# Smaller expert tiles with resident second weights, on-chip turns of the last attention sums, an unrolled bf16 threshold search, and tag work on another engine

## The chip, the cores and the metric

One core of a Trainium2 chip runs the whole program in one launch. The metric is the device time of that launch in microseconds: the median over several executions. Beside it there is one execution recorded by the hardware profiler. Five engines run their own instruction queues: TensorE (PE, with its weight loads as PEld), VectorE (DVE), ScalarE (ACT), GpSimd (POOL) and SyncE (SP, which issues DMAs). They meet only through semaphores.

## The reference

Two layers over 2048 tokens of width 128, in f32. Layer 0 mixes time and then sends each token to its two best of eight experts, beside one shared expert. Layer 1 is causal attention with 16 heads of 8, and then eight gated experts with a limited capacity.

```python
mod = (_silu(L0_c) @ L0_wmod).reshape(..., 6, 1, -1)        # shifts, scales and gates of the layer
x = x + ga * time_mix(layernorm(x) * (1 + ca) + sa)          # layer 0: a decayed running sum
h = layernorm(x) * (1 + cb) + sb
probs = softmax(h @ Wg + bg); scores, indices = top_k(probs, 2)
for e in range(8):                                            # expert e counts where a token chose it
    y = y + (gelu(h @ W1[e] + b1[e]) @ W2[e] + b2[e]) * gate[:, e:e + 1]
x = x + gb * (y + gelu(h @ Ws1 + bs1) @ Ws2 + bs2)
x = x + ga * causal_attention(layernorm(x) * (1 + ca) + sa)   # layer 1, 16 heads of 8
h = layernorm(x) * (1 + cb) + sb                              # then top 2 of 8 again, and each expert
x = x + gb * capacity_experts(h)                              # keeps its CAP = 320 highest weighted tokens
```

## The kernel before

The program is five stages, one behind the other, each a block of instruction lists for the five engines. `NT` = 2048 tokens are kept token-major in `x_tok` (128 partitions x 16 tiles x 128) and feature-major in `hT`; work over tokens goes in `NB` = 4 blocks of 512.

**`stage_mix`** does layer 0's mixing. `modulations` works out the shifts and gates; `out_weights` copies three gates, spread over 128 columns by TensorE, into `gate_rows` and gates the output weights `w_out` with the first. The rows of the second norm, `hn`, are stored to DRAM as `h_rows0`.

**`stage_gelu_moe`** is layer 0's expert stage. VectorE finds the two best experts of each token (`top2_vector`). Then each (token, expert) pair gets a slot: the slots of one expert are filled up to a multiple of `XW` = 256, so at most `XT` = 4096 / 256 + 7 = 23 tiles of 256 slots hold all pairs, whatever the routing. `w_row` says for each tile at which row of the weights in DRAM its expert begins. A slot map turns this around with TensorE: `in_chunk`, `in_part` (L605, one-hot rows) and `tagged` (row numbers and three bf16 parts of the gate, times `in_chunk`) are made on VectorE and GpSimd, and `rows_map` (L612) and `gates_map` (L621) multiply them; out come `from_row`, `to_row` and `gates` for each slot. GpSimd makes half of the row tags (L968) and all gate tags (L971). The shared expert runs beside this on TensorE (L742, L747, L753), and `add_shared` adds its blocks to `x_tok` (L893).

The tile loop then does for each tile `t`:
- GpSimd gathers the tile's rows from `h_rows0` with two indirect DMAs of 128 rows (L953), up to `XG` = 6 tiles deep, and scatters finished rows with two more (L959).
- SyncE loads `wx`, the tile's W1, W2 and biases (578 KB), into one of `XB` = 4 buffers, at the row that it reads from `w_row` into a register; it waits for the tile four back to be scaled.
- TensorE turns the rows (`turn_x`, L800), multiplies W1 (`hidden`, L809) and W2 (`back`, L820). Its order is `turn_x(t + 2)`, `hidden(t + 1)`, `back(t)`.
- ScalarE applies Gelu (L853). VectorE copies and shifts the turned rows (`copy_x`, L918), adds b2 (L927) and scales by the gates (L931) into one of three `y_rows`.

GpSimd's order in the loop is written out:

```python
for t in range(XG - 1):
    gather(t)
for t in range(XT):
    if t + XG - 1 < XT:
        gather(t + XG - 1)
    scatter(t)
```

**`stage_qkv`** adds the scattered rows, norms, and projects to q, k and v; v is projected with `wqkv[:, 2]` and gets its bias `bvB` (L1045, L1143).

**`stage_attention`** goes through 16 units, (head quad `i`, query block `g`), with `g` from 3 down to 0. TensorE makes scores (L1474), ScalarE their exponentials (L1620), and TensorE the products with v and with ones, into `o_acc` (L1493). An order of chunks, scores and products is planned ahead by `interleave`. After each unit ScalarE copies `o_acc` to `o_sb` (L1612), and SyncE stores it to `attn_sums` in DRAM, 4 DMAs of 18 KB. When the four units of a block are there, SyncE loads numerators and denominators back, VectorE takes the reciprocal of the denominators (L1581) and multiplies by it and by the gate (L1582), TensorE turns the result (L1507), and VectorE adds it to `x_tok` (L1586), norms (L1589 on) and so on to the router. For blocks 3, 2 and 1 TensorE's part (`finish`) lies inside the unit order; for block 0 it comes after the last unit.

**`stage_swiglu_moe`** must find for each expert the 320 highest weights. It searches the bits of a threshold in `ROUNDS` = 10 rounds of 3 bits, in a hardware loop: VectorE counts for 7 candidates how many weights reach each (L1868), TensorE sums the counts over the partitions of an expert (`total`, L1761, f32) and runs six further matmuls whose result is not used (`keep_busy`, L1766), and VectorE picks the bits (L1875 to L1881). Then come a slot map as above, with the gate tags on GpSimd (L1964), gathers (L1969), the expert loop (L1801, L1802, L1813) and scatters (L1976), and the sum into the output.

## Time and profile before

| | us |
|---|---|
| median of 3 runs | 925.39 (924.77 to 926.03) |
| the profiled execution | 926.29 |
| its span, first to last instruction | 924.5 |
| tile loop of the first experts | 137.6 to 246.8 |
| attention stage | 295.5 to 759 |
| threshold search | 768.7 to 806.2 |

The profile is of one execution. Times count from the first instruction of the span. "Busy" leaves out register, branch, semaphore and DMA-issuing instructions; "issue" is time in which an engine waited for nothing that the profile shows. PEclk is the share of full speed that TensorE's clock was granted. A line number is the line of the kernel, often that of a helper.

### The profile page before, as it was taken

To read this page: it belongs to the slowest core of one execution; us is meant where nothing else is said; L and a number is where in the kernel's file an instruction comes from. 1 tells how busy PE (TensorE), PEld (TensorE's weight loads), DVE (VectorE), ACT (ScalarE), POOL (GpSimd) and SP (SyncE) were. 2 spreads that over 40 slices of the span, in tenths; PEclk is the share of its full clock that TensorE was granted. 3 is DMA by queue.
4 is the path that set the end of the run, shared out by engine and by line. 5 is a ranking of instruction groups with operands and counts; after the bars stand their busy time and mean duration, and the time that the engine had idled before them with its cause. 6 is when DMAs were issued, how large, how long until landed. Compare 5 with 4: busy or idle time off the path is not lost. (4 is left out here: it accounts for less than half of the span.)

```text
span 924.5 us, 16124 instructions
## 1 busy us (share of the span) xinstructions
PE 711.5 (77%) x6326; PEld 351.0 (38%) x6326; DVE 594.3 (64%) x1093; ACT 426.2 (46%) x870; POOL 272.9 (30%) x346
## 2 busy tenths in 40 slices
PE   4857979787547569899999999999988614648991
PEld 2435569676533012222223332232333311225771
DVE  5696843323284988889888888787754147663342
ACT  2432305332225019788788888876667500001220
POOL 2573665777546900000000000000100000044742
PEclk9875979999969559999999999999989957657996
DMA  5000314555233950300000000010001032001314
GB/s 175 1 11 34 104 31 138 181 168 159 81 121 123 125 62 1 92 7 6 4 4 28 6 2 6 6 29 6 9 6 32 11 102 103 0 7 49 124 59 150
DMA packets 32522, 54.58 MB, mean 59 GB/s; under 512 B 8449, under 2 KB 16577, under 8 KB 32450
## 3 DMA queue, kind: packets, MB, share of 16 engines
q1 hardware_dynamic: 24034, 38.11, 13.2%
q0 software_dynamic: 7264, 13.38, 7.7%
q10 hardware_dynamic: 1152, 2.10, 0.6%
q8 instruction: 49, 0.80, 0.4%
q14 instruction: 23, 0.19, 0.1%
HBM read 41.57 MB, written 14.09 MB: 60 GB/s over the span
## 5 line engine op out<-in xcount | busy, mean ns | idle before, releaser
L1620 ACT ACTIVATE probs<-st 128x512 f32<-128x512 f32 (+3 forms) x640 | 306.0, 531 | 128.4 <-PE st L1474 103.2
L1561 DVE TENSOR_REDUCE chunk_max<-max 128x2 f32<-128x1024 f32 x192 | 224.2, 1218 | 19.9 <-PE max L1435 18.9
L1493 PE MATMUL o_acc<-probs,v_all 128*9 128x256 f32 (+3 forms) x2816 | 175.9, 339 | 8.6 <-ACT xc_s L1612 6.4
L1435 PE MATMUL max<-kop,qop 48*128 48x512 bf16 (+3 forms) x576 | 103.4, 377 | 29.4 <-DVE chunk_max L1561 19.0
L1474 PE MATMUL st<-qop,kop 51*128 51x512 bf16 (+3 forms) x576 | 103.6, 356 | 10.6 <-ACT probs L1620 7.0
L1649 POOL CAST max_parts<-neg_max 128x16 bf16<-128x16 f32 x16 | 3.3, 204 | 333.6 <-DVE neg_max L1572 333.6
L1493 PEld LDWEIGHTS o_acc<-probs,v_all 128*9 128x9 f32 x2816 | 46.4, 89 | 89.3 <-issue 43.0
L1840 ACT ACTIVATE act_g<-g_ps 128x320 f32<-128x320 f32 x32 | 14.0, 438 | 126.7 <-PE u_ps L1802 126.7
L1474 PEld LDWEIGHTS st<-qop,kop 51*128 51x128 bf16 x576 | 28.0, 93 | 102.1 <-ACT probs L1620 93.2
L1435 PEld LDWEIGHTS max<-kop,qop 48*128 48x128 bf16 x576 | 26.8, 95 | 91.7 <-DVE chunk_max L1561 46.0
L959 POOL DMA_INDIRECT y_two<-y_rows,to_row x46 | 45.5, 989 | 23.2 <-issue 13.1
L953 POOL DMA_INDIRECT x_rows<-h_rows,from_row x46 | 45.0, 977 | 17.5 <-issue 13.1
L853 ACT ACTIVATE sd_s<-hid,wx 128x256 f32<-128x256 f32 x48 | 20.5, 474 | 58.6 <-PE hid L809 58.6
L1558 DVE TENSOR_REDUCE chunk_max<-max 128x8 f32<-128x1024 f32 x32 | 38.9, 1225 | 12.6 <-PE max L1431 12.6
L809 PE MATMUL hid<-x_slots,wx 128*128 128x256 f32 x184 | 43.6, 380 | 0.5 <-issue 0.5
L1925 DVE TENSOR_TENSOR gated<-act_g,u_ps 128x320 f32<-128x320 f32 x32 | 15.6, 487 | 38.2 <-ACT act_g L1840 38.2
L809 PEld LDWEIGHTS hid<-x_slots,wx 128*128 128x128 f32 x184 | 33.2, 190 | 4.3 <-issue 0.7
L1563 DVE TENSOR_REDUCE chunk_max<-max 128x2 f32<-128x768 f32 x32 | 30.0, 952 | 7.1 <-PE max L1435 6.9
L853 ACT ACTIVATE hid_sb<-hid,wx 128x256 f32<-128x256 f32 x44 | 18.9, 474 | 29.8 <-PE hid L809 29.8
L1581 DVE RECIPROCAL hT<-hT 128x512 f32<-128x512 f32 x4 | 13.4, 3346 | 28.7 <-DMA hT<-attn_sums 28.7
L1976 POOL DMA_INDIRECT y_two<-y_rows,to_row x24 | 23.0, 959 | 28.9 <-DVE y_rows L1933 19.1
L1565 DVE TENSOR_REDUCE chunk_max<-max 128x4 f32<-128x512 f32 (+1 forms) x32 | 30.1, 950 | 1.0 <-PE max L1435 0.9
(310 smaller groups left out, 1107.7 us busy)
## 6 DMA issues: line engine op xcount, KB each, us to landing
wx<-in_wx SPq DMA_DIRECT2D x23, 578.0 KB, 4.1
qk_parts<-parts_sb SPq DMA_DIRECT2D x8, 384.0 KB, 2.5
qop<-qk_parts POOLq DMA_DIRECT2D x36, 64.0 KB, 7.6
h_rows<-hn SPq DMA_DIRECT2D x8, 256.0 KB, 2.4
xc_s<-y_two SPq DMA_DIRECT2D x8, 256.0 KB, 5.5
y_second<-y_two ACTq DMA_DIRECT2D x8, 256.0 KB, 6.0
y_two<-in_zeros SPq DMA_DIRECT2D x1, 2048.0 KB, 9.0
wgt<-in_wg SPq DMA_DIRECT2D x8, 256.0 KB, 2.8
```

The source lines that it names most:

```text
L809: pe.matmul(hid_ps[f][:, 0:XW], w[:, blk(f, 128)], x_slots[:, t % 3, :], start=True, stop=True).then_inc(hid_ready, 1)
L853: act.activation(hid[FC * p + f][:, 0:XW], hid_ps[f][:, 0:XW], ACT.Gelu, bias=w[:, F + FC * D + f:F + FC * D + f + 1]).then_inc(gelu_done, 1)
L953: pool.indirect_dma_start(x_rows[:, t % XG, c, :], None, A["h_rows0"], bass.IndirectOffsetOnAxis(M.from_row[:, 2 * t + c:2 * t + c + 1], 0 ...
L959: pool.indirect_dma_start(A["y_two0"], bass.IndirectOffsetOnAxis(M.to_row[:, 2 * t + c:2 * t + c + 1], 0), y_rows[:, t % 3, c, :], None).t ...
L1435: last = pe.matmul(bank[:, a, k * width:(k + 1) * width], S.qop[rows(a), 2 * i + p, blk(4 * g + r, 128)], S.kop[rows(a), 2 * i + p, TB * c ...
L1474: pe.matmul(banks[a][:, off:TB], S.kop[rows_max(a), 2 * i + p, blk(kt, 128)], S.qop[rows_max(a), 2 * i + p, TB * g + off:TB * (g + 1)], st ...
L1493: last = pe.matmul(o_ps[32 * j:32 * j + VW, start:stop], S.v_all[:, tile, QUAD * i + j, :], probs[:, s % NPROBS, j, start:stop], start=(fi ...
L1558: dve.tensor_reduce(own[:, :, 1, p, :].rearrange("q r a -> q a r"), bank[:, :, :].rearrange("q a (r w) -> q a r w", r=4), AX.X, ALU.max).t ...
L1561: dve.tensor_reduce(own[:, r, 2 + c, p, :], bank[:, :, :], AX.X, ALU.max).then_inc(chunk_done, 1)
L1563: dve.tensor_reduce(own[:, r, 0, p, :], bank[:, :, 0:width], AX.X, ALU.max).then_inc(chunk_done, 1)
L1565: dve.tensor_reduce(own[:, r, 0, :, :].rearrange("q p a -> q a p"), bank[:, :, 0:2 * width].rearrange("q a (p w) -> q a p w", p=2), AX.X, ...
L1620: act.activation(probs[:, s % NPROBS, j, off:TB], st_ps[n % 3][:, off:TB], ACT.Exp, scale=DK ** -0.5).then_inc(st_free, 1)
```

## The change

1. **Tiles of the first experts.** `XW` goes from 256 to 128, so `XT` = 39 tiles; `XG` goes to 8. A tile is one gather, one scatter, one transpose, four hidden matmuls of 128 columns and four for the result. W1 with b1 (`w1`, 516 columns) is loaded for each tile, still four buffers; its load waits for the Gelu of the tile four back. W2 and b2 of all eight experts are loaded once into `w2` at the start of the stage; TensorE and VectorE read the tile's expert number from `expert_of` into a register and address `w2` with it.
2. **Tag work.** In both expert stages all tags are made on VectorE, the gate tags behind `rows_from_map`; the shared expert's additions follow, and TensorE does its fourth block before the gate map. GpSimd multiplies the v weights and bias by layer 1's attention gate instead, in the first expert stage; `out_weights` makes that gate's row.
3. **Attention.** The last query block's four units are not stored. After each, TensorE turns `o_sb` (`turn_unit`), and VectorE divides and adds per unit.
4. **Threshold search.** The ten rounds are written out, counts are bf16, `total` multiplies bf16 ones, and `keep_busy` runs five.

```diff
-XW = 256
+XW = 128
-XG = 6
-NCHUNK = 2 * XT
-WX = F + FC * D + FC + D
+XG = 8
+NCHUNK = XT
+WA = F + FC
+WX = WA + FC * D + D
...
             def out_weights():
                 dve.wait_ge(mod_mm, 3)
-                link(dve.tensor_copy(S.gate_rows[:, :, :], mod_ps[:, 128:512].rearrange("p (g d) -> p g d", g=3)))
+                link(dve.tensor_copy(S.gate_rows[:, 3, :], logits_ps[:, 128:256]))
+                link(dve.tensor_copy(S.gate_rows[:, 0:3, :], mod_ps[:, 128:512].rearrange("p (g d) -> p g d", g=3)))
...
+def tag_gates(dve, M, done):
+    for s in range(3):
+        dve.tensor_tensor(M.tagged[:, :, 2 + s, :], M.in_chunk[:, :, :], M.wide(M.gate_tags[:, s, :]), ALU.mult).then_inc(done, 1)
...
         def _(sp):
-            sp.wait_ge(w_row_ready, 1)
+            for e in range(E):
+                sp.dma_start(w2[:, e, :], A["wx0"][blk(e, 128), WA:WX]).then_inc(w2_in, 16)
+            sp.wait_ge(w_row_ready, 2)
             for t in range(XT):
                 if t >= XB:
-                    sp.wait_ge(y_scaled, t - XB + 1)
+                    sp.wait_ge(gelu_done, FC * (NB + t - XB + 1))
                 row = sp.value_load(w_row[0:1, t:t + 1], min_val=0, max_val=(E - 1) * 128)
-                sp.dma_start(wx[t % XB][:, :], A["wx0"][bass.ds(row, 128), :]).then_inc(wx_in[t % XB], 16)
+                sp.dma_start(w1[t % XB][:, :], A["wx0"][bass.ds(row, 128), 0:WA]).then_inc(w1_in[t % XB], 16)
...
+            def expert(t):
+                return pe.value_load(expert_of[0:1, t:t + 1], min_val=0, max_val=E - 1)
...
-                for c in range(2):
-                    for f in range(FC):
-                        last = pe.matmul(y_ps[p][:, blk(c, D)], hid[FC * p + f][:, blk(c, 128)],
-                                         wx[t % XB][:, F + f * D:F + (f + 1) * D], start=(f == 0), stop=(f == FC - 1))
+                for f in range(FC):
+                    last = pe.matmul(y_ps[p][:, 0:D], hid[FC * p + f][:, 0:XW],
+                                     w2[:, bass.ds(e, 1), blk(f, D)].rearrange("p e c -> p (e c)"),
+                                     start=(f == 0), stop=(f == FC - 1))
...
             for t in range(XT):
+                e = expert(t)
                 if t + 2 < XT:
                     turn_x(t + 2)
                 if t + 1 < XT:
                     hidden(t + 1)
-                back(t)
+                back(t, e)
...
             dve.wait_ge(mapped, 1)
             rows_from_map(dve, link, S, M, map_ps, rows_ready)
-            add_shared(2)
+            dve.wait_ge(gate_split, 4)
+            tag_gates(dve, M, gates_tagged)
+            for b in range(NB):
+                add_shared(b)
...
             def scale(t):
+                e = dve.value_load(expert_of[0:1, t:t + 1], min_val=0, max_val=E - 1)
                 dve.wait_ge(y_ready, t + 1)
...
+            def turn_unit(u):
+                i = UNITS[u][0]
+                pe.wait_ge(o_free, u + 1)
+                if i == NQ - 1:
+                    pe.wait_ge(S.x_ready, 3 * NB - 1)
+                for t in range(4):
+                    last = pe.matmul(unit_sums(i)[:, t, :, :].rearrange("p j c -> p (j c)"), o_sb[:, u % 2, blk(t, 128)],
+                                     S.ident.rearrange("p (j c) -> p j c", c=32)[:, :, 0:VW], start=True, stop=True)
+                last.then_inc(unit_turned, 1)
...
+                else:
+                    for i in range(NQ):
+                        dve.wait_ge(unit_turned, max(i + 1, NQ - 1))
+                        sums = unit_sums(i)
+                        link(dve.reciprocal(unit_inv[:, :, :], sums[:, :, :, DK]))
+                        link(dve.tensor_tensor(unit_out[:, :, :, :], sums[:, :, :, 0:DK],
+                                               unit_inv[:, :, :].unsqueeze(3).to_broadcast([128, 4, QUAD, DK]), ALU.mult))
+                        part = x[:, :, blk(i, QUAD * DK)].rearrange("p t (j d) -> p t j d", d=DK)
+                        last = dve.tensor_tensor(part, part, unit_out[:, :, :, :], ALU.add)
...
-            with pe.Fori(1, ROUNDS) as r:
-                keep_busy(6)
-                total(r * NCAND + NCAND, S.same_expert, NCAND)
+            for r in range(1, ROUNDS):
+                keep_busy(5)
+                total(r * NCAND + NCAND, same_expert, NCAND)
...
-            with dve.Fori(0, ROUNDS) as r:
-
+            for r in range(ROUNDS):
                 for j in range(NCAND):
                     dve.tensor_scalar(reach[:, j, :], w_t[:, :], cand[:, j:j + 1].bitcast(F32), None, ALU.is_ge, ALU.add,
                                       accum_out=count[:, j:j + 1]).then_inc(counted, 1)
```

## Rows read from the trace of the kernel before

**Rows 1.** The profile's first part: busy time of each engine over the span.
```profile
PE 711.5 (77%) x6326; PEld 351.0 (38%) x6326; DVE 594.3 (64%) x1093; ACT 426.2 (46%) x870; POOL 272.9 (30%) x346
```

**Rows 2.** Windows: us, busy time (count) of PE, PEld, DVE, ACT, POOL, PEclk, DMA share, GB/s.
```profile
137.60:246.80 109.20, 89.55 (x598) 81.53 (x598) 34.84 (x89) 39.38 (x92) 76.22 (x79) 1.00 0.51 151
...
230.00:240.00 10.00, 6.56 (x43) 5.81 (x42) 3.21 (x8) 3.20 (x8) 7.70 (x8) 1.00 0.56 161
```

**Rows 3.** Timeline, GpSimd's indirect transfers: first gather, first scatter, steady loop, last scatter.
```profile
123.92 1.23 POOL L953 DMA_INDIRECT x_rows<-h_rows,from_row  x1 [3.83 <-DVE to_row L631]
...
145.98 1.00 POOL L959 DMA_INDIRECT y_two<-y_rows,to_row  x1 [7.09 <-DVE y_rows L931]
...
200.27 0.99 POOL L953 DMA_INDIRECT x_rows<-h_rows,from_row  x1 [0.30 <-issue]
...
205.41 0.99 POOL L953 DMA_INDIRECT x_rows<-h_rows,from_row  x1 [0.30 <-issue]
...
250.32 0.97 POOL L959 DMA_INDIRECT y_two<-y_rows,to_row  x1 [0.30 <-issue]
```

**Rows 4.** Timeline, one tile on TensorE; then the weight load behind a scaled tile.
```profile
148.37 1.89 PE L809 MATMUL hid<-x_slots,wx 128*128 128x256 f32 x8
...
150.10 1.95 PE L820 MATMUL shared<-wx,sd_s 128*128 128x128 f32 x16
...
152.10 1.89 PE L809 MATMUL hid<-x_slots,wx 128*128 128x256 f32 x8
...
184.06 0.61 DVE L931 SCALAR_TENSOR_TENSOR y_rows<-y_tmp,gates,gate_rows 128x128 f32<-128x128 f32 x2
...
185.41 0.34 SPq L704 DMA_DIRECT2D wx<-in_wx  x1
```

**Rows 5.** Timeline, maps of the first experts and the shared expert beside them.
```profile
103.27 1.76 DVE L897 TENSOR_TENSOR in_chunk<-chunk_f,maps 128x736 bf16<-128x736 f32 x2
...
108.08 13.08 DVE L605 TENSOR_TENSOR in_part<-part_f,maps 128x1024 bf16<-128x1024 f32 x4
...
109.28 10.80 POOL L971 TENSOR_TENSOR tagged<-in_chunk,gate_tags 128x1472 bf16<-128x1472 bf16 x3
...
115.07 0.82 PE L612 MATMUL aside<-tagged,in_part 128*128 128x92 bf16 x16
...
123.95 6.16 PE L753 MATMUL shared<-w2g,sd_s 128*128 128x128 f32 x32
...
131.97 1.12 PE L747 MATMUL shared<-b2g,one_row 1*128 1x512 f32 x2
...
133.02 3.84 PE L753 MATMUL shared<-w2g,hid_sb 128*128 128x128 f32 x32
...
137.73 0.63 PE L800 MATMUL shared<-consts_s,x_rows 128*128 128x128 f32 x4 [0.87 <-DVE x_tok L893]
```

**Rows 6.** Timeline, maps of the second experts.
```profile
815.17 0.96 DVE L1904 TENSOR_TENSOR in_chunk<-chunk_f,maps 128x768 bf16<-128x768 f32 x1
...
825.29 0.50 PE L612 MATMUL g_ps<-tagged,in_part 128*128 128x48 bf16 x8 [0.63 <-DVE in_part L605]
...
826.42 0.50 PE L612 MATMUL g_ps<-tagged,in_part 128*128 128x48 bf16 x8 [0.64 <-DVE in_part L605]
```

**Rows 7.** Timeline, end of attention, and eight small f32 matmuls before it.
```profile
702.91 1.06 PE L1519 MATMUL max<-wr,hT 128*128 128x8 f32 x8
...
736.39 0.60 ACT L1612 ACTIVATE xc_s<-o_acc 128x512 f32<-128x512 f32 x1 [0.53 <-PE o_acc L1493]
...
750.33 0.87 DVE L1589 BATCH_NORM_STATS2 stats<-x_tok 128x6 f32<-128x128 f32 x4
```

**Rows 8.** Timeline, one round of the threshold search.
```profile
778.29 0.39 PE L1761 MATMUL t_ps<-count,consts_s 128*128 128x7 f32 x2 [1.67 <-DVE reach L1868]
...
779.94 0.35 DVE L1868 TENSOR_SCALAR_CACHE_REDUCE reach<-w_t,cand 128x128 f32<-128x128 f32 x1 [0.41 <-DVE thr L1881]
```

**Rows 9.** Timeline, VectorE's copy ahead of the first layer's output weights.
```profile
36.92 0.53 DVE L454 COPY gate_rows<-mod_ps 128x384 f32<-128x384 f32 x1
```

More of the change, by code:

```diff
@@ L305, in _ @@
                                  start=True, stop=True)
+            last = pe.matmul(logits_ps[:, 128:256], S.mod[:, 6 + GA:7 + GA].to_broadcast([128, 128]), S.ident, start=True, stop=True)
             last.then_inc(mod_mm, 1)
@@ L784, in _ @@
                 back_shared(2, u)
+            bias_shared(3)
+            for u in range(4):
+                back_shared(3, u)
             pe.wait_ge(gates_tagged, 3)
@@ L808, in hidden, with back @@
                     pe.wait_ge(gelu_done, FC * (NB + t - 1) + f + 1)
-                    pe.matmul(hid_ps[f][:, 0:XW], w[:, blk(f, 128)], x_slots[:, t % 3, :], start=True, stop=True).then_inc(hid_ready, 1)
-            def back(t):
+                    pe.matmul(hid_ps[f][:, 0:XW], w1[t % XB][:, blk(f, 128)], x_slots[:, t % 3, :],
+                              start=True, stop=True).then_inc(hid_ready, 1)
+            def back(t, e):
                 p = t % 2
@@ L1032, in _ @@
         def _(pe):
-            pe.wait_ge(S.qkv_in, 64)
+            pe.wait_ge(S.v_gated, 2)
             def project(b):
@@ L1214 @@
 TURN_AT = {u: n for n, u in TURNS.items()}
+UNIT_TURNS = {2 * FIRST_STEP[_u + 1] + 2: _u for _u in range(NU - NQ, NU - 1)}
 def chunk_columns(n):
@@ L1390, in _ @@
                     max_rows(u)
-                else:
+                elif UNITS[u][1]:
                     store(u)
@@ L1688, in stage_swiglu_moe @@
         rank = sb("rank", [128, 128])
-        count = sb("count", [128, NCAND])
+        count = sb("count", [128, NCAND], BF16)
+        ones_16 = sb("ones_16", [128, 2, 128], BF16)
         need = sb("need", [128, 1])
@@ L1959, in _ @@
         def _(pool):
+            pool.tensor_copy(ones_16[:, :, :], S.consts[:, 128:384].rearrange("p (k n) -> p k n", k=2)).then_inc(ones_ready, 1)
             pool.wait_ge(S.tops_ready, 1)
             split_gates(pool, R, M, gate_split)
-            pool.wait_ge(in_chunk_ready, 1)
-            for s in range(3):
-                pool.tensor_tensor(M.tagged[:, :, 2 + s, :], M.in_chunk[:, :, :], M.wide(M.gate_tags[:, s, :]), ALU.mult).then_inc(gates_tagged, 1)
             def gather(e):
```

215 lines of the change are left out of this document (106 added, 109 removed).

## The prediction

> **What bounds the kernel now.** I read the page's busy times first, then the windows by stage, then the timeline inside each stage the diff touches, asking each time which engine never waits. Over the whole span no engine is full: TensorE is busy 77%, VectorE 64%, GpSimd only 30% [rows 1]. An average over the span says little here, because the change touches four separate stretches with four different limits.
>
> The tile loop of the first experts, 137.6 to 246.8, has TensorE at the full granted clock and busy for 89.6 of 109.2 us, GpSimd 76.2 [rows 2]. GpSimd's share understates it. In the steady loop its indirect transfers follow each other with a fixed gap of 0.30 "issue" and nothing else: four (two gathers, two scatters, one tile) take 205.41 - 200.27 = 5.14 us, 1.285 each [rows 3]. TensorE alone would need 152.10 - 148.37 = 3.73 us per tile [rows 4]. So GpSimd's instruction count sets the loop. The first scatter starts at 145.98 after GpSimd idled 7.09 us for the first result, and 80 more starts bring the last one's end to 251.3: 80 x 1.285 = 102.8, plus 2.5 of waits at the tail, where only scatters remain and TensorE is the slower one.
>
> Before the loop VectorE sets the start: four `in_part` operations take 13.08 us while GpSimd multiplies tags for 10.80 us beside them [rows 5]. The same operation with GpSimd idle takes 826.42 - 825.29 = 1.13 us in the second stage [rows 6]. The tag work slows VectorE by a factor of nearly three.
>
> After attention, the last sums are copied at 736.39 and VectorE starts the statistics only at 750.33: 13.9 us, nearly all a round trip through DRAM and a 512-wide reciprocal [rows 7]. In the threshold search ten rounds on VectorE, with one wait on TensorE each, set everything [rows 8].
>
> **The change part by part.**
>
> *First layer.* One more copy of 128 columns out of PSUM, 0.53 for 384 columns [rows 9], so about 0.3 for 128, on the chain to the output weights: +0.3 (0 to +0.7 with the matmul that feeds it).
>
> *Maps of the first experts.* The tags cover 32 x 39 = 1248 elements. 768 took 0.96 with GpSimd idle [rows 6], so 1248 take about 1.5. `in_chunk` and two row tags: 4.5 from 103.3, then four `in_part` 4 x 1.13 = 4.5: ready at 112.3 in place of 121.2 [rows 5]. TensorE reaches its map matmuls only at 115.07 and needs 32 x 0.051 = 1.6 (16 took 0.82) [rows 5], so the map is done at 116.8, limited by TensorE now, in place of 122.0 (121.16 and 0.8 for the last matmuls). GpSimd's first gather [rows 3] moves by the same 5.2, from 123.92 to 118.7. The gates' tag work on VectorE, 3 x 1.5 = 4.5, now lies behind the row numbers (117.8), and `add_shared(0)` behind it: 122.9. The fourth block of the shared expert must wait for it (its PSUM bank), then takes 4.9 (131.97 to 136.86, bias and products): 127.8. The gate map's 32 wider matmuls, some 2.1: 129.9, in place of 137.73 for the first transpose of the loop [rows 5]. Bounds: if TensorE falls to half clock here as it did in the 32 matmuls at 123.95, 6.16 in place of 3.84 [rows 5], 2.3 is given back for each of two blocks.
>
> *First tile.* From the first transpose (137.73) to the first scatter (145.98) were 8.25 [rows 3, 5]. Two hidden layers and one product, about 1.9 each [rows 4], halve with half the columns: 5.35. The value load on TensorE adds up to 0.7 (below): first scatter at 136.0, 10.0 earlier. The eight gathers ahead of it end by 129.2, so they do not delay it.
>
> *The loop.* Transfers fall from 46 + 46 to 39 + 39. After the first scatter's start 31 gathers and 39 scatters are left, 70 x 1.285 = 90.0 in place of 102.8: -12.8. At the tail eight scatters stand alone; with y buffers three deep and TensorE ahead I take 1.1 of waits for 2.5: -1.4. The stage ends at 227.1: -24.2 in all.
>
> This needs TensorE to keep under 2.57 per tile. The old tile is 34 passes of 128 columns (two transposes, eight hidden passes twice as wide, sixteen products) in 3.73, 0.110 each [rows 4]; the new one has 1 + 8 + 8 = 17: 1.87. New is the register: a load from SBUF per tile, and addresses worked out from it for four matmuls. The nearest rows are SyncE's: the weight DMA whose row comes from a loaded register starts at 185.41, 0.74 after the scaled rows that release it (184.06 + 0.61) [rows 4]. On TensorE the cost lies between 0 (hidden behind queued passes) and 0.7 with the per-matmul addresses on top, for which no row exists; twice the load, 1.4, is my upper end. I take 0.35, half the load: 2.2 per tile, under GpSimd's 2.57. ScalarE (four activations of 0.3 to 0.4) and VectorE (a copy, an add, a scaling of 0.3 each, plus the load in the wait for TensorE) stay under 2.
>
> W1 is loaded 39 times, four tiles ahead, about 10 us before use, so nothing waits. All of W2 (2.6 MB) is asked for as the stage begins, over 30 us before its first use; the loop's mean was 151 GB/s [rows 2]. The three gated tag multiplications and gating V on GpSimd lie in its idle time before 118.
>
> *Attention.* For the last query group four f32 transposes per unit replace store, reload and the long reciprocal. Eight such passes took 1.06 [rows 7]. Three units are turned inside the loop, where the next products wait for the same copy; nearly the full 1.06 is added to a chain of TensorE and ScalarE, minus some 0.2 of slack: +2.6 (0 to +5.6, the upper end at half clock). After the last copy (736.99): turn 1.2, then reciprocal, product and sum on 128 x 128, 0.9 with the semaphore: 2.3 in place of 13.3, -11.0. Net -8.4.
>
> *Threshold search.* Unrolling takes away the loop's jump: VectorE sat 0.41 idle before each round [rows 8]; I take 0.38 of it. bf16 makes one pass of the count's two, 0.39 [rows 8], saving about 0.17. Ten rounds of 0.55 and three later counts: -6.0 (-4 if only the jump goes, -7.5).
>
> *Maps of the second experts.* `in_part` and tags free of GpSimd: from the end of `in_chunk` at 816.13 to the start of the last map matmuls at 826.42 were 10.3; 2 x 0.97 + 4 x 1.13 = 6.5 are left: -3.8 [rows 6]. The gate tags (2.9) now run while the gathers land, so they cost nothing; were that cover gone they would.
>
> **The sum.** +0.3 - 24.2 - 8.4 - 6.0 - 3.8 = -42.1. The profiled execution took 926.29 around its span of 924.5, and the median is 925.39; the same 42.1 off the median gives 883.3, and I say 884.
>
> **The rivals.**
>
> *TensorE becomes the loop's bound through the register.* For it: the load blocks an in-order sequencer, and four matmuls per tile need an address. Against: passes are queued ahead. At 2.9 per tile the stage ends at 135.0 + 38 x 2.9 + 1.8 = 247.0, 19.9 later than forecast: 904; at 2.7, 896. Range of the case 889 to 906.
>
> *The unit turns cost what they save.* If each turn also delays the exponentials behind it, 2.5 us for each of three in the loop and 1 more at the end: attention gains 3 in place of 8.4, 889.
>
> *The other side: TensorE's clock falls in the loop.* It was granted in full at 82% busy; the new loop asks 1.9 of 2.57 us, 74%, in shorter bursts. A half clock doubles 17 passes to 3.8 a tile: the stage ends at 135 + 38 x 3.9 + 2 = 285, 58 later than forecast, 942. The change turns slower once a tile takes more than (251.3 + 17.9 - 136.8) / 38 = 3.5 us. Against it: from 230 to 240, with 6.56 of 10 us busy, the full clock was kept [rows 2]. "TensorE: Matmul & The Clock Gate" of the Trainium skill ("Part 1: The HAM clock gate") ties the clock to how busy TensorE recently was, which is what would bring this case about.
>
> **How the numbers follow.** Forecast 0.60, the register 0.25, the turns 0.10, the clock 0.04, something that cancels all 0.01. The forecast's own bounds are 875 to 892 (attention -11.0 to -5.4, search -7.5 to -4, maps and start +5). With the turns inside it and most of the register case, 875 to 903 leaves out under 2 in 10. A measurement here tells 0.2%, 1.9 us, from no change; faster 0.95, same 0.01, slower 0.04.
>
> **What would show it.** Right: GpSimd's transfers 1.285 apart through the loop with "issue" alone before them, first gather near 118.6, first scatter near 136, last end near 227; `in_part` at 1.13; statistics of the last group 2 to 3 us after the last copy; rounds of 3.1. Wrong: scatters that wait for `y_rows` all through the loop, TensorE with 0.5 us or more of "issue" per tile (register), PEclk under 1.0 in the loop (clock), or TensorE waiting on weights.

## The result and the profile after

The changed kernel took 884.51 us (median of 4 runs, 882.54 to 885.76), the kernel before 925.71 beside it (924.77 to 927.71): ratio 0.955, 95% interval 0.9525 to 0.9576. The profiled execution took 882.54 around a span of 880.7, against 926.29 and 924.5.

Below are the page's busy line, one window over the tile loop (fields as in [rows 2]), and the timeline of GpSimd's indirect transfers: start, duration, what it is, and in brackets the idle time before it and what ended that. They answer to [rows 1 to 3].

```profile
PE 691.7 (79%) x6365; PEld 342.2 (39%) x6399; DVE 588.4 (67%) x1133; ACT 431.2 (49%) x934; POOL 240.1 (27%) x327
```

```profile
137.00:222.00 85.00, 70.22 (x590) 67.57 (x589) 33.20 (x104) 39.59 (x139) 63.60 (x65) 0.98 0.56 154
```

```profile
119.04 1.68 POOL L962 DMA_INDIRECT x_rows<-h_rows,from_row  x1 [22.65 <-DVE to_row L640]
121.03 2.16 POOL L962 DMA_INDIRECT x_rows<-h_rows,from_row  x1 [0.30 <-issue]
...
134.72 1.00 POOL L967 DMA_INDIRECT y_two<-y_rows,to_row  x1 [4.04 <-DVE y_rows L942]
136.02 0.97 POOL L962 DMA_INDIRECT x_rows<-h_rows,from_row  x1 [0.30 <-PE shared L810]
...
182.27 0.97 POOL L962 DMA_INDIRECT x_rows<-h_rows,from_row  x1 [0.30 <-issue]
183.54 0.99 POOL L967 DMA_INDIRECT y_two<-y_rows,to_row  x1 [0.30 <-issue]
...
222.51 0.97 POOL L967 DMA_INDIRECT y_two<-y_rows,to_row  x1 [1.04 <-DVE y_rows L942]
...
225.84 0.97 POOL L967 DMA_INDIRECT y_two<-y_rows,to_row  x1 [0.57 <-POOLq L656]
```

A gather and a scatter, which are one tile now, take 2.57 us, with a gap of 0.30 us before each as before: GpSimd still sets the loop, with 78 transfers in place of 92. The stage ends at 226.81 in place of 251.29. GpSimd stands idle at two places: 4.04 us ahead of the first scatter, and some 2.6 us in all (beyond the 0.30 each) ahead of four of the last scatters.

Next comes TensorE around the maps and at the loop's start, where GpSimd's queue does not yet hold it back; then VectorE's part of the maps. They answer to [rows 4, 5].

```profile
116.04 1.30 PE L621 MATMUL aside<-tagged,in_part 128*128 128x78 bf16 x32
...
129.41 0.39 PE L810 MATMUL shared<-consts_s,x_rows 128*128 128x128 f32 x2
...
137.36 0.27 PE L810 MATMUL shared<-consts_s,x_rows 128*128 128x128 f32 x1
...
139.26 0.27 PE L810 MATMUL shared<-consts_s,x_rows 128*128 128x128 f32 x1
```

```profile
107.41 4.63 DVE L614 TENSOR_TENSOR in_part<-part_f,maps 128x1024 bf16<-128x1024 f32 x4
117.39 0.20 DVE L637 TENSOR_SCALAR gates<-aside 128x39 f32<-128x39 f32 x1 [5.34 <-PE aside L621]
```

From one transpose to the next are 139.26 - 137.36 = 1.90 us with no gap: the register's load is not to be seen. The four `in_part` operations take 4.63 us in place of 13.08. Then VectorE waits 5.34 us, because TensorE works through the shared expert before it reaches the map products at 116.04.

The last four blocks show the end of attention [rows 7], one round of the search and the ten `reached` operations together [rows 8], and the second maps [rows 6].

```profile
716.13 0.60 ACT L1653 ACTIVATE xc_s<-o_acc 128x512 f32<-128x512 f32 x1 [0.53 <-PE o_acc L1506]
...
716.78 1.26 PE L1517 MATMUL max<-consts_s,xc_s 128*128 128x36 f32 x8 [0.72 <-ACT xc_s L1653]
...
719.08 0.87 DVE L1628 BATCH_NORM_STATS2 stats<-x_tok 128x6 f32<-128x128 f32 x4
```

```profile
748.25 0.19 PE L1802 MATMUL t_ps<-count,ones 128*128 128x7 bf16 x1 [0.57 <-DVE reach L1910]
...
748.47 0.17 DVE L1915 TENSOR_SCALAR_CACHE_REDUCE reached<-t_ps 128x7 f32<-128x7 f32 x1 [0.21 <-PE t_ps L1802]
...
749.14 0.35 DVE L1910 TENSOR_SCALAR_CACHE_REDUCE reach<-w_t,cand 128x128 f32<-128x128 f32 x1
```

```profile
L1915 DVE TENSOR_SCALAR_CACHE_REDUCE reached<-t_ps x10: 165/166/167, 739.7 to 765.9; 128x7 f32<-128x7 f32 x10
```

```profile
777.38 4.63 DVE L614 TENSOR_TENSOR in_part<-part_f,maps 128x1024 bf16<-128x1024 f32 x4
...
784.03 1.15 POOL L2009 DMA_INDIRECT x_rows<-h_rows,from_row  x1 [46.65 <-DVE to_row L640]
```

From the start of the last copy to the statistics are 2.95 us (13.94 before). The ten rounds are (765.9 - 739.7) / 9 = 2.91 us apart.

By stages, in us:

- from the start up to the last scatter: -24.5
- attention, from its first maximum product on TensorE to the statistics: -6.7
- the search with the three counts behind it, up to `in_chunk`: -9.5 (46.45 to 36.97)
- the second maps: -3.6
- all else: +0.5

The sum is -43.8, which is 880.7 - 924.5.

### The profile page after: what moved, and what is told of

It is laid out like the page before. It is cut to its first block and busy times, and to the rows that moved or that the text cites. A ratio compares the mean times of both kernels' runs of the same rounds, so it can differ in the third digit from the quotient of the medians.

```text
span 880.7 us, 16804 instructions
## 1 busy us (share of the span) xinstructions
PE 691.7 (79%) x6365; PEld 342.2 (39%) x6399; DVE 588.4 (67%) x1133; ACT 431.2 (49%) x934; POOL 240.1 (27%) x327
## 5 line engine op out<-in xcount | busy, mean ns | idle before, releaser
L1506 PE MATMUL o_acc<-probs,v_all 128*9 128x256 f32 (+3 forms) x2816 | 178.0, 342 | 6.3 <-ACT xc_s L1653 4.5
L820 PE MATMUL hid<-x_slots,w 128*128 128x128 f32 x312 | 43.2, 283 | 15.4 <-issue 15.4
L962 POOL DMA_INDIRECT x_rows<-h_rows,from_row x39 | 39.5, 1013 | 34.2 <-DVE to_row L640 22.7
L820 PEld LDWEIGHTS hid<-x_slots,w 128*128 128x128 f32 x312 | 38.7, 195 | 18.3 <-issue 18.1
L967 POOL DMA_INDIRECT y_two<-y_rows,to_row x39 | 38.5, 987 | 18.2 <-DVE y_rows L942 9.1
L867 ACT ACTIVATE sd_s<-hid,w 128x128 f32<-128x128 f32 x80 | 23.1, 368 | 35.8 <-PE hid L820 35.7
L2009 POOL DMA_INDIRECT x_rows<-h_rows,from_row x24 | 23.1, 964 | 53.7 <-DVE to_row L640 46.7
L867 ACT ACTIVATE hid_sb<-hid,w 128x128 f32<-128x128 f32 x76 | 21.7, 368 | 25.4 <-PE hid L820 25.4
L2016 POOL DMA_INDIRECT y_two<-y_rows,to_row x24 | 23.0, 960 | 29.5 <-DVE y_rows L1975 24.6
```

The costliest lines, as they stand in the source:

```text
L820: pe.matmul(hid_ps[f][:, 0:XW], w1[t % XB][:, blk(f, 128)], x_slots[:, t % 3, :], start=True, stop=True).then_inc(hid_ready, 1)
L867: act.activation(hid[FC * p + f][:, 0:XW], hid_ps[f][:, 0:XW], ACT.Gelu, bias=w1[t % XB][:, F + f:F + f + 1]).then_inc(gelu_done, 1)
L962: pool.indirect_dma_start(x_rows[:, t % XG, :], None, A["h_rows0"], bass.IndirectOffsetOnAxis(M.from_row[:, t:t + 1], 0)).then_inc(x_in[t ...
L967: pool.indirect_dma_start(A["y_two0"], bass.IndirectOffsetOnAxis(M.to_row[:, t:t + 1], 0), y_rows[:, t % 3, :], None).then_inc(y_out[t % 3 ...
L1506: last = pe.matmul(o_ps[32 * j:32 * j + VW, start:stop], S.v_all[:, tile, QUAD * i + j, :], probs[:, s % NPROBS, j, start:stop], start=(fi ...
L2009: pool.indirect_dma_start(x_rows[0:n, ST * e + c, :], None, A["h_rows1"], bass.IndirectOffsetOnAxis(M.from_row[0:n, ST * e + c:ST * e + c ...
```

## The experiments

Twelve kernels ran in three groups, each with the kernel before beside it (926.43, 927.47, 926.67). One median of 4 to 7 runs is good to some 3 us here, so stretches of the traces decide wherever they can. Letters A and B are the two theories of each expectation.

### The three small changes, one undone at a time

**Search back as before.**

```diff
-            for r in range(ROUNDS):
+            with dve.Fori(0, ROUNDS) as r:
-        count = sb("count", [128, NCAND], BF16)
+        count = sb("count", [128, NCAND])
-                ... step[:, :], float(2 ** (NBITS - ROUND_BITS * (r + 1))), None
+                ... step[:, :], S.consts[:, bass.ds(r + 392, 1)], None
```

> The changed kernel with the threshold search alone put back as before: ten turns of a hardware loop on both engines, f32 counts and ones, six filler products, the power of two read from a table at a register's column. Theory A, which is the trace's: the search gave 9.5 us (8.3 in the ten rounds, 1.2 in the three counts behind them), so this kernel is 9.5 us above the changed one, about 894, and its round is 3.66 to 3.86 us again in place of 2.90. Theory B, the prediction's own sizing: the search gave 6.0 and the remaining 3.5 us of that stretch came from elsewhere (the stretch before it left the clock in another state); then this kernel is at 890.5 and its rounds stay below 3.5 us.

893.35 us, ratio 0.9645 (0.9618 to 0.9672). The ten `reached` operations:

```profile
L1913 DVE TENSOR_SCALAR_CACHE_REDUCE reached<-t_ps x10: 165/166/167, 747.8 to 780.9; 128x7 f32<-128x7 f32 x10
```

The rounds are (780.9 - 747.8) / 9 = 3.68 us, and from the first `reach` to `in_chunk` are 45.83 us in place of 36.97. Theory A holds: the search is worth 8.9 us here, not 6.0.

**Tags back on GpSimd.**

```diff
-            tag_gates(dve, M, gates_tagged)
+            for c in range(2):
+                pool.tensor_tensor(M.tagged[:, second, c, :], M.in_chunk[:, second, :], ...)
+            tag_gates(pool, M, gates_tagged)
```

> The changed kernel with the tag products put back on GpSimd in both expert layers: the second half of the row tags and all gate tags of the first, the gate tags of the second. Theory A (GpSimd's products slow VectorE's comparisons beside them): the four comparisons of the first layer take about 3.3 us each again in place of 1.13 to 1.16, the first gather starts about 5 us later, and the 39 tiles end as much later since GpSimd's transfers set their pace; in the second layer 3.6 us. Sum 8 to 9 us, 892 to 893 us. Theory B (the slower comparisons of before came from other work of that time, such as the shared expert's products, and the tag products are merely moved): the comparisons stay near 1.2 us, the first gather comes at most 2 us later, second layer under 1.5; 884 to 888 us.

889.72 us, ratio 0.9602 (0.9572 to 0.9631). VectorE and GpSimd:

```profile
106.98 11.77 DVE L614 TENSOR_TENSOR in_part<-part_f,maps 128x1024 bf16<-128x1024 f32 x4
119.55 0.20 DVE L637 TENSOR_SCALAR gates<-aside 128x39 f32<-128x39 f32 x1 [0.80 <-PE aside L621]
```

```profile
108.00 9.68 POOL L596 TENSOR_TENSOR tagged<-in_chunk,gate_tags 128x1248 bf16<-128x1248 bf16 x3
121.18 1.23 POOL L963 DMA_INDIRECT x_rows<-h_rows,from_row  x1 [3.51 <-DVE to_row L640]
```

The mechanism is A's: 2.94 us for one `in_part`, 1.16 without GpSimd beside it. Its price in the first layer is not: of the 7.1 us only 2.1 reach the first gather (121.18 against 119.04), since here VectorE waits 0.80 for TensorE and in the changed kernel 5.34.

Once the tags are off GpSimd, TensorE is the limit, and the gain goes by its granted clock. Here are its 24 products of the shared expert ahead of the maps, in the changed kernel and in the kernel with ten gathers ahead (below), whose code is the same up to there:

```profile
100.32 4.19 PE L764 MATMUL shared<-w2g,sd_s 128*128 128x128 f32 x24
```

```profile
100.00 2.84 PE L764 MATMUL shared<-w2g,sd_s 128*128 128x128 f32 x24
```

From the start of `in_chunk` to the first gather are 14.8 us where TensorE was granted 1.00 from 100 to 118 (three traces), 16.1 to 16.5 at 0.91 or 0.92 (six traces, the changed kernel's among them) and 17.1 at 0.82 (search back, though its edit lies in another stage). With the tags on GpSimd it is 18.3, at 1.00. So the move of the tags is worth 1.2 to 3.5 us, and 3.5 at the same clock. The kernel before has 20.65, also at 1.00; its difference to 18.3, some 2.4 us, came with the tiles, whose maps have 39 columns in place of 46. In the second layer, where TensorE has nothing else to do, `in_chunk` to first gather is 13.35 in place of 9.62: the full 3.7.

**The last block through memory again.**

```diff
-                elif UNITS[u][1]:
+                else:
                     store(u)
-                if m in UNIT_TURNS:
-                    turn_unit(UNIT_TURNS[m])
```

> The changed kernel with the last block of attention put back: its four units are stored and loaded again through memory and turned as num and den. Theory A: the tail after the last copy is 13.9 us in place of 2.95 (+11.0), and the three turns that were put between the products of the last block no longer stand there; if they are what lengthened attention by 4.3 us, the stretch from the first maximum to the last copy is 440.9 again, and the kernel is 6.7 us above the changed one, about 891. Theory B: the lengthening came from something else (the layer's start, the memory traffic), the stretch stays at 444 to 445, and the kernel is 11 us above, about 895.

890.56 us, ratio 0.9616 (0.9588 to 0.9644). VectorE behind the last copy, which starts at 713.71:

```profile
721.68 3.35 DVE L1605 RECIPROCAL hT<-hT 128x512 f32<-128x512 f32 x1 [20.21 <-DMA hT<-attn_sums]
...
727.69 0.87 DVE L1611 BATCH_NORM_STATS2 stats<-x_tok 128x6 f32<-128x128 f32 x4
```

There are 13.98 us from the last copy to the statistics: the tail is +11.0. For the stretch before it, the table gives the times between one unit's copy and the next, worked out from the timelines of ScalarE, in the last four intervals. Each holds one unit of the last block; where a kernel turns units, one turn stands in each of 13, 14 and 15.

| kernel | 12 | 13 | 14 | 15 |
|---|---|---|---|---|
| before | 9.27 | 8.42 | 11.80 | 5.60 |
| last block through memory | 9.26 | 8.42 | 10.83 | 5.61 |
| tiles alone (below) | 9.14 | 8.43 | 14.11 | 5.60 |
| changed | 9.20 | 9.44 | 11.80 | 7.66 |
| changed, again | 10.36 | 10.44 | 11.89 | 6.62 |
| search back | 9.27 | 10.43 | 12.10 | 6.62 |
| five buffers (below) | 9.13 | 9.44 | 10.83 | 6.62 |

Intervals 13 and 15 are the same to 0.01 wherever no turn stands in them, 14.02 together; with the turns they are 16.06 to 19.45 in eleven traces, median 17.06. So two turns cost 3.0 us (2.0 to 5.4), and the third nothing that stands out of interval 14's scatter. A turn alone is 1.0 (8.42 to 9.44, 5.60 to 6.62). Where interval 15 is 7.66 the window of that unit shows a granted clock of 0.78; it was 1.00 in the kernel before.

```profile
708.50:716.10 7.60, 6.64 (x98) 2.97 (x98) 2.52 (x9) 4.42 (x14) 0.00 (x0) 0.78 0.01 2
```

The rest of attention's difference is not the turns. The intervals before repeat to some hundredths of a microsecond from kernel to kernel (38.37, 37.94, 28.79), but in single ones, others in each execution, 1.45 us more appear. Interval 3 is 39.4 in four kernels, and in one of them, search back, 10 us of it ran at a granted clock of 0.83, with 1.00 behind them.

```profile
443.04:453.04 10.00, 9.51 (x92) 2.01 (x92) 8.00 (x8) 8.32 (x17) 0.00 (x0) 0.83 0.05 10
453.04:463.04 10.00, 9.68 (x109) 2.60 (x102) 8.92 (x9) 8.31 (x16) 0.87 (x4) 1.00 0.00 0
```

Interval 1 is 38.78 in the kernel before and 38.46 with fourteen gathers (below), but 39.95 to 41.16 in the twelve other traces, with turns or without. In the changed kernel, where it is 41.16, its first 5 us ran at half clock; the same 5 us of the kernel before were granted 1.00.

```profile
359.42:364.42 5.00, 4.75 (x36) 0.83 (x34) 3.55 (x4) 3.08 (x7) 0.00 (x0) 0.50 0.41 114
```

Whether the change brings that about, one trace of the kernel before cannot tell. From the first maximum product to the last copy are 440.9 us in the kernel before, 442.5 here, where A said 440.9 and B 444 to 445, and between 442.4 and 453.4 in the kernels with the turns.

**All three undone.** The three edits together.

> All three put back: what is left of the change is the 39 tiles of 128 slots with W1 loaded for each and W2 resident, addressed by a register. If the parts add up (9.5, 8.5, 6.7) it stands 24.7 us above the changed kernel, about 909, that is 16 to 17 us below the kernel before. GpSimd issues 14 transfers fewer (78 in place of 92) at 1.285 us, which is 18.0 us: the prediction's account of the tiles. Rival: the tile change alone gives nothing on its own since TensorE becomes the bound once the head start is gone; then this kernel is within 5 us of the kernel before, above 920.

908.32 us, ratio 0.9809 (0.9783 to 0.9836): 18.1 us faster than the kernel before. The rival falls. But that this is 14 x 1.285 = 18.0, the transfers saved, is luck. Four of the 14 stood ahead of the first scatter, where GpSimd stands idle anyway (7.09 us before, 7.37 here). In the traces the first gather comes 2.2 us earlier (121.75), from there to the first scatter are 4.7 us less (17.33 in place of 22.06), and from there to the end of the last one 14.3 less (91.04 in place of 105.31), of which 10 x 1.285 = 12.9 are transfers. The stage ends 21.2 us earlier, and attention's stretch above took 4.3 us more.

### What sets the pace of the tiles

**Ten gathers ahead.**

```diff
-            for t in range(XG - 1):
+            for t in range(XG + 2):
                 gather(t)
             for t in range(XT):
-                if t + XG - 1 < XT:
-                    gather(t + XG - 1)
+                if t + XG + 2 < XT:
+                    gather(t + XG + 2)
```

> The changed kernel, in which GpSimd issues ten gathers ahead of the first scatter in place of seven (no buffer more: the turns free them). Theory A, GpSimd's issue sets the pace of the tiles: the three gathers fill 3.85 us of the 4.04 us that it stands idle ahead of the first scatter, and the last scatter ends earlier by that, less what the end gives back, where ten scatters in place of seven follow without a gather between and TensorE's 1.9 us a tile is slower than 1.285: 3 x 0.62 = 1.9 us. Net 2 us earlier, the stretch from first gather to last scatter 105.8 in place of 107.8. Theory B, TensorE or the tile's chain sets the pace: the stretch stays at 107.8 (0.3 either way).

With the loop's own first one, that makes eleven gathers ahead of the first scatter in place of eight.

**Five result buffers.**

```diff
-        y_rows = sb("y_rows0", [128, 3, D])
+        y_rows = sb("y_rows0", [128, YB, D])   # YB = 5, a semaphore for each
-                if t >= 3:
-                    dve.wait_ge(y_out[t % 3], 16 * (t // 3))
+                if t >= YB:
+                    dve.wait_ge(y_out[t % YB], 16 * (t // YB))
```

> The changed kernel with five result buffers (y_rows) in place of three. Theory A: in the loop VectorE's wait for a free buffer only shows GpSimd's pace, so nothing moves there; at the end TensorE is two tiles further ahead and the last four scatters no longer wait (1.37, 1.04, 0.82 and 0.57 us over 0.30 issue now): 2.6 us less, first gather to last scatter 105.2. Theory B: three buffers hold the loop up as well (a scatter's landing is on the path); then the loop itself gets faster too and the stretch falls below 103.5.

In the kernels with five buffers some semaphores elsewhere are also merged into others.

**Both.**

> Both: ten gathers ahead and five result buffers. Theory A: 3.85 and 2.6 us add up now, since TensorE is five tiles ahead and the ten last scatters find their rows ready: 6.4 us, first gather to last scatter 101.4, close to the floor of 78 transfers x 1.285 = 100.2; the kernel near 878. Theory B (TensorE sets the pace): at most 2.6 us.

| kernel | first gather to end of last scatter | median | ratio to before |
|---|---|---|---|
| changed | 107.8 | 884.51 | 0.9550 (0.9525 to 0.9576) |
| changed, again (below) | 106.6 | 883.52 | 0.9529 (0.9492 to 0.9567) |
| ten ahead | 104.7 | 882.05 | 0.9519 (0.9488 to 0.9551) |
| five buffers | 105.4 | 878.92 | 0.9487 (0.9455 to 0.9518) |
| both | 102.4 | 877.73 | 0.9468 (0.9436 to 0.9499) |

The first scatter with ten gathers ahead, then first scatter and the last two with both:

```profile
133.06 1.00 POOL L967 DMA_INDIRECT y_two<-y_rows,to_row  x1 [0.30 <-DVE y_rows L942]
```

```profile
134.91 1.00 POOL L968 DMA_INDIRECT y_two<-y_rows,to_row  x1 [0.30 <-DVE y_rows L943]
...
219.10 0.96 POOL L968 DMA_INDIRECT y_two<-y_rows,to_row  x1 [0.81 <-DVE y_rows L943]
220.64 0.97 POOL L968 DMA_INDIRECT y_two<-y_rows,to_row  x1 [0.58 <-POOLq L657]
```

The idle 4.04 is down to 0.30. The stretches came out at 104.7, 105.4 and 102.4 where A said 105.8, 105.2 and 101.4, and B 107.8, under 103.5 and at most 2.6 less. In five traces whose tile loop is the changed kernel's the stretch is 106.6 to 107.8, so the three gains are 1.9 to 3.1, 1.2 to 2.4 and 4.2 to 5.4 us. In a sixth (search back) it is 110.4: GpSimd stood idle 5.66 us ahead of the first scatter, with a granted clock of 0.91 from 128 to 140, and the last six scatters waited for results. GpSimd's issue is the bound as long as TensorE keeps its clock: fill GpSimd's idle time and the stage gets shorter by that time, less what the tail gives back.

**Five register loads a tile.**

```diff
             for t in range(XT):
+                for _ in range(4):
+                    expert(t)
                 e = expert(t)
```

> The changed kernel in which TensorE loads its register five times for each tile in place of once. Theory A: TensorE's queue reads a register while the array works off what was handed to it, and a tile has room up to GpSimd's 2.57 us: one load costs nothing, and four more either nothing at all or, if each holds the queue for 0.5 us or more, up to 39 x (1.9 + 4 x 0.6 - 2.57) = 67 us, which then shows the price of a load. Theory B, the prediction's: a load lies bare in the queue with 0.3 us (1.9 and 0.3 were its 2.2 us a tile): the tile takes 1.9 + 5 x 0.3 = 3.4 us and the stretch 39 x 0.83 = 32 us more. In the first nine tiles, ahead of GpSimd's pace, the spacing of the turns tells it directly: 1.9 or more.

953.76 us, ratio 1.0282 (1.025 to 1.0313): slower than the kernel before by 26 us. TensorE over one tile:

```profile
154.05 0.30 PE L810 MATMUL shared<-consts_s,x_rows 128*128 128x128 f32 x1 [2.05 <-issue]
...
158.26 0.30 PE L810 MATMUL shared<-consts_s,x_rows 128*128 128x128 f32 x1 [2.06 <-issue]
```

A tile takes 158.26 - 154.05 = 4.21 us in place of 1.90, so the four loads more cost 0.58 each in the mean, and the stretch is 178.0 in place of 107.8, 70 us more where A gave up to 67 and B 32. The rival's mechanism, a load that stands bare in TensorE's queue, is real; with one load a tile it does not show. By the mean a tile would have room for one more (1.90 + 0.58 = 2.48, under 2.57) and not for two (3.06), but no run has two or three: how much of a second or third would be hidden as well is not shown.

### What in the search gave the time

**f32 again, still written out.** Only `count` and the ones are f32.

> The changed kernel with the search still written out, but counts and ones in f32 again (two passes for each total in place of one). The search's gain was 9.5 us: 8.3 in ten rounds (3.66 to 3.86 us, now 2.90) and 1.2 behind them. Theory A: bf16 gave 0.19 us a round and the 1.2 us behind, the writing out 0.57 (0.38 for the jump, 0.19 for the two operations with an operand addressed by a register): this kernel is 3.1 us above the changed one, its round 3.09 us. Theory B: most came from bf16, since at half clock the two passes cost twice as much: 5 us or more above it, round 3.4 or more.

**The power of two from a fixed column of the table.**

```diff
-                ... step[:, :], float(2 ** (NBITS - ROUND_BITS * (r + 1))), None
+                ... step[:, :], S.consts[:, r + 392:r + 393], None
```

> The changed kernel with the power of two of each round read from the table of constants, at a fixed column, in place of the number in the instruction. Theory A: of the 0.19 us a round that found_bits and cand gained, all came with the register's address; a fixed column costs nothing, round 2.90 us, same time. Theory B: it is the operand read from memory that costs; round 2.98 to 3.09, 1 to 2 us above the changed kernel.

891.53 us (0.9568 to 0.9658) and 884.59 us (0.9520 to 0.9598). The `reached` operations of both, and one f32 total:

```profile
L1913 DVE TENSOR_SCALAR_CACHE_REDUCE reached<-t_ps x10: 165/166/166, 741.2 to 770.9; 128x7 f32<-128x7 f32 x10
```

```profile
750.45 0.60 PE L1801 MATMUL t_ps<-count,consts_s 128*128 128x7 f32 x2 [0.57 <-DVE reach L1908]
...
751.09 0.17 DVE L1913 TENSOR_SCALAR_CACHE_REDUCE reached<-t_ps 128x7 f32<-128x7 f32 x1 [0.61 <-PE t_ps L1801]
```

```profile
L1915 DVE TENSOR_SCALAR_CACHE_REDUCE reached<-t_ps x10: 165/166/166, 739.1 to 765.8; 128x7 f32<-128x7 f32 x10
```

| search | round | granted clock over the rounds | first `reach` to `in_chunk` |
|---|---|---|---|
| hardware loop, f32, table by register (search back) | 3.68 | 0.86 | 45.8 |
| written out, f32, number | 3.30 | 0.50 | 42.1 |
| written out, bf16, table | 2.97 | 0.66 | 37.6 |
| written out, bf16, number (the change) | 2.91 | 0.62 | 37.0 |

The first two rows can't be subtracted as they stand, because their clocks differ. The loop's single rounds can be told apart: in three traces they are 3.65 to 3.70 us where the f32 total takes 0.39, and 3.85 to 3.91 where it takes 0.59 or 0.60, as all ten do in the second row. At the same half clock, writing out therefore gave 3.86 - 3.30 = 0.56 us a round (one filler product fewer on TensorE included), and bf16 0.39. At full clock a round went from 3.65 to 2.91, which beside the same 0.56 leaves some 0.2 for bf16. VectorE's operations behind `reached` show what the 0.56 are, first in the kernel before (it goes on in [rows 8]), then in the changed one:

```profile
778.71 0.17 DVE L1875 TENSOR_SCALAR_CACHE_REDUCE reached<-t_ps 128x7 f32<-128x7 f32 x1 [0.40 <-PE t_ps L1761]
...
779.04 0.21 DVE L1878 TENSOR_SCALAR found_bits<-step,consts_s 128x1 int32<-128x1 f32 x1 [0.15 <-DVE reached L1875]
779.29 0.17 DVE L1880 TENSOR_TENSOR cand<-next_cand,found_bits 128x7 int32<-128x7 int32 x1
```

```profile
748.68 0.15 DVE L1918 TENSOR_SCALAR found_bits<-step 128x1 int32<-128x1 f32 x1
748.87 0.17 DVE L1920 TENSOR_TENSOR cand<-next_cand,found_bits 128x7 int32<-128x7 int32 x1
```

From `cand` to the next `reach` were 779.94 - 779.29 = 0.65 us and are 749.14 - 748.87 = 0.27: 0.38 for the jump. From `reached` to `cand` were 779.29 - 778.71 = 0.58 and are 0.40: 0.18 for an operand that is no longer read at a register's column. By the kernel with the fixed column 0.06 of these are the number in place of the table, so 0.12 went with the register. So of the second run's theories the truth is between. Of the first's, A is right on writing out (0.57 said) and B on the size of bf16.

The reason for that size stands in the f32 total: 0.60 us with VectorE idle 0.61 before `reached`, where the same two passes took 0.39 in the round of [rows 8]. TensorE was at half clock through all ten rounds:

```profile
738.51:771.00 32.49, 24.82 (x63) 9.58 (x65) 25.45 (x196) 0.00 (x0) 0.00 (x0) 0.50 0.04 16
```

In the kernel before it was granted 0.73 over its ten rounds (five totals took 0.39 us, five 0.59 to 0.60), and 0.62 in the changed kernel, where the bf16 total takes 0.19 or less in every round. So bf16 takes off a pass, and with it nearly all of the search's dependence on the clock: the rounds are 2.90 or 2.91 us in nine traces, at granted clocks of 0.62 to 0.74. Why the clock differs from one search to the next is not shown.

### A version that uses all of it

**Fourteen gathers.** Twelve `x_rows` buffers, five result buffers, fourteen gathers ahead of the first scatter, and:

```diff
-            for f in range(FC):
-                hidden_shared(3, f)
             for n in range(4):
                 maps_of(n)
+            for f in range(FC):
+                hidden_shared(3, f)
```

> Five result buffers, twelve x_rows buffers, twelve gathers and more ahead of the first scatter, and TensorE's map products put ahead of the last block of the shared experts' hidden products. Theory A: VectorE's comparisons end at 112.0 us, but the maps wait until 116.0 for TensorE, which works through its queue; put first they start at 112.6, the first gather at 115.6 in place of 119.0, and with buffers for fourteen gathers GpSimd never stands idle: the stretch from first gather to last scatter stays at 102.4, and the last scatter ends at 218 (226.8 in the changed kernel, 221.6 with ten gathers and five buffers); kernel near 874. Theory B: the first tile comes later since shared products now stand behind the maps and TensorE is the bound by the end: no earlier than 221.

**The changed kernel once more.**

> The changed kernel itself once more, beside the three others on one chip, as a base for them: 884 to 885 us. Its attention stretch shows whether the 4.3 us over the kernel before are the turns (the two intervals in which they stand bare, 9.4 and 7.7 us against 8.4 and 5.6) or the clock's falls (steps of 1.45 us in single units, at another place in each execution): theory A, the turns are 3.0 us in each execution and the rest, up to 8 us, is falls.

874.76 us, ratio 0.9433 (0.9403 to 0.9463), and 883.52 us, 0.9529 (0.9492 to 0.9567): the intervals lie apart. TensorE's map products and GpSimd's transfers with fourteen gathers:

```profile
112.69 1.31 PE L622 MATMUL aside<-tagged,in_part 128*128 128x78 bf16 x32
```

```profile
115.70 1.68 POOL L962 DMA_INDIRECT x_rows<-h_rows,from_row  x1 [19.40 <-DVE to_row L641]
...
209.95 0.97 POOL L967 DMA_INDIRECT y_two<-y_rows,to_row  x1 [1.83 <-DVE y_rows L942]
...
221.16 0.97 POOL L967 DMA_INDIRECT y_two<-y_rows,to_row  x1 [0.57 <-POOLq L657]
```

The first gather moves to 115.70 as expected, but the stage ends at 222.13, where B put it, not at 218. With fourteen gathers ahead, fourteen scatters stand alone at the end. Seven of them go out at GpSimd's pace of 1.27 us; the last seven come 1.5 to 2.8 us apart, since TensorE's 1.90 us a tile has become the bound. What used up its lead shows on VectorE and TensorE:

```profile
204.39 0.29 DVE L939 TENSOR_TENSOR y_tmp<-shared,w_all 128x128 f32<-128x128 f32 x1 [3.50 <-DMA y_two<-y_rows,to_row]
```

```profile
206.93 1.91 PE L831 MATMUL shared<-w_all,sd_s 128*128 x8
```

VectorE waits 3.50 us until a scatter frees a result buffer, even with five of them, and TensorE stands idle 1.98 us behind it. TensorE's next product takes 1.91 us in place of 1.06, at a granted clock of 0.66 from 205 to 210. Against ten gathers ahead and five buffers nothing is shown to be gained: the intervals overlap and both stages end near 222.

The changed kernel's second trace has 447.2 us from first maximum to last copy (445.2 in the first), 17.06 in intervals 13 and 15, and steps of 1.45 us in intervals 6 and 9, where the first had none: theory A of that run.

## Why the prediction was right, and where not

- **What bounds the loop.** Right: GpSimd's 1.285 us from transfer to transfer, shown by filling its idle time. First gather 119.04 (118.7 forecast), first scatter 134.72 (136.0), last scatter's end 226.81 (227.1). The stage gave 24.5 with the first layer, forecast 23.9. The 0.3 for the extra copy does not stand out: `in_chunk` starts at 103.27 in the kernel before, at 102.93 in the changed one, and anywhere from 102.57 to 104.03 in the others.
- **Sizes inside that term that cancel.** The load was given 0.7 us ahead of the first scatter and 0.35 a tile, and shows in neither: from the first transpose (129.41, forecast 129.9) to the first scatter are 5.31 us, where 5.35 + 0.7 was said, and a tile on TensorE is 1.90, where 2.2 was said. So the first scatter came 1.3 early. The tail's waits were taken as 1.1 and by the same sum are 226.81 - 134.72 - 70 x 1.285 = 2.1. That the end was hit to 0.3 is partly luck.
- **The register rival.** It did not come, but not for want of a price: four loads more cost 0.58 us each, and with them TensorE did become the loop's bound (4.21 us a tile).
- **The map term.** Right in its number and in naming TensorE as the limit, with some luck: the 4.9 us (5.2 forecast) hold for the 0.91 that TensorE was granted there, and at 1.00 they would be some 6. Taken alone, the tags' move is worth 1.2 to 3.5 us at the first gather, by that clock, and it slows the first two gathers, which now run beside VectorE's tag products: 1.68 and 2.16 us, against 1.23 and 0.95 where GpSimd makes the tags.
- **Attention.** Tail -11.0, as forecast. The turns were forecast as +2.6 and measured +3.0 in the two intervals that repeat. The two traces show +4.3 in all; the rest lies in other units, which are longer in kernels with and without the turns and ran at a lower granted clock in the two windows above. With the turns' 3.0 the net is -8.0 against -8.4; as the traces stand it is -6.7.
- **The search: the term that was mis-sized.** Forecast -6.0 (bounds -4 to -7.5), measured -9.5 between the two traces and 8.9 by undoing it, outside its own bounds. The 0.38 for the jump was right. Not in the sum were the 0.18 us a round for operands read at a register's column. The 0.17 for bf16 came from one total of 0.39 at full clock; it is some 0.2 there but 0.39 at half clock, which half of the rounds of the kernel before had. And the three later counts gave 1.2 where 0.5 was taken.
- **The second maps.** -3.8 forecast, -3.6 measured, 3.7 when undone.
- **The sum.** -42.1 forecast and -43.8 in the trace: 3.5 us more from the search, 1.7 less from attention, and small differences elsewhere. The median, 884.51, came nearer to 884 than the terms did, and that is luck: the misses go both ways.

## What to carry to other kernels

Count what the slow issuer has to issue and read its gap, not its busy share: GpSimd, 30% busy over the span, was the bound. What counts is the transfers that it issues while it is the bound: here the ten fewer behind the first scatter, not the four ahead of it. A lead at one end (gathers) has to be matched by buffers at the other (results), or the idle time only moves to the tail. Price a pass that another engine waits for at the clock that TensorE will have in that place. Compare stage by stage over several traces, with the granted clock beside each, before a difference of 1 or 2 us is put down to an edit.

## What the hardware showed that was not expected

- TensorE's register load is free once per tile, and four more cost 0.58 us each in the mean, with 17 passes between: 1.90 us a tile with one load, 4.21 with five. The Trainium skill ("DMA: Bandwidth & Descriptors", section "Latency and other measured facts") gives a floor of about 600 ns for such a load; the 0.58 is close to it.
- GpSimd's tag products slow VectorE's comparisons from 1.16 to 2.94 us. The other way round, the first two gathers take 1.68 and 2.16 us in the eleven traces where they run beside VectorE's tag products, and 1.23 and 0.95 in the three where they do not. The Trainium skill ("SBUF — State Buffer", section "Who interferes with whom") says that a VectorE operation with two inputs in SBUF contends with a GpSimd operation that reads SBUF, for ports that one of them holds at a time; the first number agrees. The same section infers that such an operation of VectorE leaves GpSimd's writing of descriptors alone; the second number speaks against that.
- Most of attention's units repeat to some hundredths of a microsecond between kernels, except for steps of 1.45 us that land in other units each time; the one in search back's trace lies at a lower granted clock (0.83).
- The clock that TensorE is granted can differ between kernels in a stage whose code is the same: 1.00, 0.91 and 0.82 ahead of the first maps, which moves the first gather by up to 2.3 us after `in_chunk`.
- The two f32 passes of a total with seven columns take 0.39 us at full clock and 0.60 at half; the one bf16 pass takes 0.18 and 0.19.
